# A new static order of the work items on four engines

**Profile.** The page is one execution under the profiler, slowest core; times in us unless marked ns, Lnnn a source line. Parts: engine busy times, 40 slices in busy tenths (PEclk is TensorE's granted clock), DMA queues, the critical chain, the costliest instruction groups (busy, mean ns, idle before and its releaser), DMA issues.

```text
span 117.0 us, 3182 instructions; the slowest of 8 cores (116.6 to 117.0 us)
## 1 busy us (share of the span) xinstructions
PE 107.7 (92%) x1122; PEld 85.8 (73%) x1122; DVE 79.7 (68%) x221; ACT 87.5 (75%) x217; POOL 78.5 (67%) x87
## 2 busy tenths in 40 slices
PE   5999999999997999999899999989699999989780
PEld 4665756767896878789788888769488977878650
DVE  1439896992966855599739955895992184555762
ACT  4044699499796799929997999899849979982440
POOL 0507999999999998789848993995999102501200
PEclk9999999999999999999999999999999999999998
DMA  3799995310000001200000004000000021000010
GB/s 70 170 282 305 306 284 177 109 34 0 8 0 0 6 0 42 49 6 3 0 0 6 0 3 91 8 0 0 0 6 0 0 59 38 0 22 6 3 45 22
DMA packets 3887, 6.32 MB, mean 54 GB/s; under 512 B 558, under 2 KB 1966, under 8 KB 3872
## 3 DMA queue, kind: packets, MB, share of 16 engines
q1 hardware_dynamic: 3872, 6.12, 18.9%
HBM read 4.79 MB, written 0.26 MB: 43 GB/s over the span
## 4 chain that ended last, share of the span: by engine, by line
PE 42%; POOL 29%; ACT 10%; DVE 9%; issue 7%; DVEq 0%; ACTq 0%; POOLq 0%
PE psum L1136 6%; POOL k_rnorm L455 6%; POOL q_rnorm L461 6%; PE psum L915 4%; POOL qa L467 4%; POOL ka L486 4%; POOL ka L480 3%; PE psum L1067 3%; ACT prob L584 3%; PE psum L950 3%; POOL qa L473 3%; PE psum L1084 3%; PE psum L1046 2%; PE psum L1075 2%; POOL wqkv_lo L449 2%
## 5 line engine op out<-in xcount | busy, mean ns | idle before, releaser
L584 ACT ACTIVATE prob<-psum,nmax 128x128 f32<-128x128 f32 x64 | 17.5, 387 | 1.7 <-DVE nmax L787 1.5
L455 POOL TENSOR_TENSOR k_rnorm<-k_ssq_c,minus_half 128x8 f32<-128x8 f32 x8 | 13.1, 1643 | 6.7 <-DVE k_ssq_c L748 6.7
L1136 PE MATMUL psum<-hnT,w_sb 128*114 128x128 f32 (+1 forms) x96 | 13.8, 280 | 0.7 <-ACT hnT L608 0.7
L461 POOL TENSOR_TENSOR q_rnorm<-q_ssq_c,minus_half 128x8 f32<-128x8 f32 x8 | 13.2, 1645 | 0.1
L1136 PEld LDWEIGHTS psum<-hnT,w_sb 128*114 128x114 f32 (+1 forms) x96 | 11.5, 178 | 2.0 <-ACT hnT L608 1.2
L945 PE MATMUL psum<-wqkv_sb,hT 128*128 128x512 f32 x24 | 12.4, 609 | 0.0
L440 POOL TENSOR_SCALAR var_eps<-mean_var 128x1 f32<-128x1 f32 x12 | 2.7, 222 | 14.4 <-DVE mean_var L699 14.4
L620 ACT ACTIVATE gl<-psum,b_sb 114x128 f32<-114x128 f32 (+1 forms) x24 | 8.5, 367 | 4.5 <-PE psum L1136 4.2
L467 POOL TENSOR_TENSOR qa<-qa,qb 128x512 f32<-128x512 f32 x8 | 10.2, 1270 | 1.9 <-DVE qb L771 1.9
L787 DVE TENSOR_REDUCE nmax<-psum 128x4 f32<-128x512 f32 x16 | 10.4, 681 | 1.0 <-PE psum L1037 1.0
L836 DVE SCALAR_TENSOR_TENSOR hidT<-psum,b_sb,gl 114x128 f32<-114x128 f32 (+1 forms) x24 | 7.9, 345 | 3.8 <-ACT gl L620 3.5
(11 more groups left out here) (130 smaller groups left out, 303.2 us busy)
## 6 DMA issues: line engine op xcount, KB each, us to landing
wqkv_sb<-in_wqkv SPq DMA_DIRECT2D x6, 256.0 KB, 9.5
v_mid<-v_sb SPq DMA_DIRECT2D x8, 130.0 KB, 2.3
w_sb<-in_w SPq DMA_DIRECT2D x1, 682.0 KB
wo_sb<-in_wo SPq DMA_DIRECT2D x1, 512.0 KB, 10.2
late_sb<-in_late SPq DMA_DIRECT2D x1, 450.5 KB, 9.1
decode_sb<-in_decode SPq DMA_DIRECT2D x1, 448.0 KB, 7.2
rotate_sb<-in_rotate SPq DMA_DIRECT2D x2, 192.0 KB, 5.2
w_sb<-in_w SPq DMA_DIRECT2D x1, 342.0 KB
```

The source lines that it names most:

```text
L455: pool.tensor_tensor(k_rnorm[:, n % NT, :], k_ssq_c[:, n % 2], minus_half[:], ALU.pow).then_inc(k_rnorm_ready, 1)
L461: pool.tensor_tensor(q_rnorm[:, n % NT, :], q_ssq_c[:, n % 2], minus_half[:], ALU.pow).then_inc(q_rnorm_ready, 1)
L584: ins = act.activation(prob[:, n % 2, e, j * P:(j + 1) * P], S[e][:, j * P:(j + 1) * P], ACT.Exp, bias=nmax[:, n % 2, e, j:j + 1])
L1136: ins = pe.matmul(bank[0:H, cols], w1_sb[:, l, f], hnT[:, n % 2], start=True, stop=True)
```

**Timings so far.**

| what | before |
|---|---|
| time, median of 3 runs | 119.48 us (119.25 to 119.98) |
| span of the profiled execution, first to last instruction | 117.0 us (slowest core; cores 116.6 to 117.0) |
| PE busy | 107.7 us, 92% |
| ACT busy | 87.5 us, 75% |
| DVE busy | 79.7 us, 68% |
| POOL busy | 78.5 us, 67% |
| POOL busy, 10 to 40 us | 29.2 of 30 us |
| PE busy, 50 to 100 us | 47.3 of 50 us |
| ACT busy, 40 to 50 us and 50 to 60 us | 9.64 and 7.61 of 10 us |
| table loads on ACT | 10 of 1.28 us |
| chain that ended last | PE 42%, POOL 29%, ACT 10%, DVE 9%, issue 7% |

**Computes.**

```python
xn = layernorm(x)
# branch s: causal attention over the 256 tokens of a sequence
q = xn @ w_dec
a = softmax(where(j < i, q @ xn.T, -inf))              # row 0 keeps entry 0
s = tanh(concat([xn, a @ xn]) @ w_out.T + b_out)
# branch g: two layers, 8 heads of 64, local windows of 64 with one window of look-back
h = xn
for l in range(2):
    q, k, v = split(shift_token(h) @ wqkv[l], 3)
    q, k = l2norm(q) * q_scale[l], l2norm(k) * k_scale[l]
    q, k = rotary_xpos(q, k)
    h = h + local_attention(8 * q, k, v) @ wo[l]
    t = layernorm(shift_token(h)) * ln_g[l] + ln_b[l]
    a, g = split(t @ w1[l] + b1[l], 2)
    h = h + (a * gelu(g)) @ w2[l] + b2[l]              # 341 hidden features
out = x + s * silu(h)
```

**Patch.** Only the numbers in `ORDER` change. No instruction, operand, shape or semaphore is touched; the items of PE, ACT, DVE and POOL are issued in another sequence, and the DMA queue's sequence stays. Products that write the same PSUM bank keep their sequence among each other. The numbers of the old and the new table are places in two different sequences, so only their order within a table says something. Some of the lines:

```diff
--- before.py
+++ after.py
@@ -48,92 +48,92 @@
 ORDER = {
-        "keep_busy": [1, 2, 3, 4, 5, 6, 7, 8, 9, 11, 12, 14, 17, 19, 20, 21, 24, 25, 27, 30, 31, 32, 33, 36, 37, 39,
-        40, 41, 42, 43, 44, 46, 47, 48, 50, 51, 58, 59, 64, 65, 73, 74, 82, 83, 85, 87, 88, 123, 124, 125],
-        "x_transpose": [26, 49, 95, 105, 258, 315, 374, 427],
-        "k_project": [34, 66, 107, 159, 266, 330, 387, 447],
-        "q_project": [53, 89, 115, 142, 270, 326, 390, 435],
...
-        "k_transpose": [121, 164, 202, 262, 332, 392, 454, 488],
-        "scores": [133, 175, 212, 284, 343, 412, 460, 495],
-        "p_transpose_even": [152, 197, 231, 316, 378, 442, 476, 520],
...
-        "apply_values": [169, 216, 275, 339, 401, 466, 493, 536],
-        "output": [193, 245, 296, 359, 431, 484, 508, 553],
...
-        "up": [221, 226, 242, 280, 290, 293, 335, 337, 354, 395, 397, 410, 490, 492, 504, 534, 539, 549, 551, 557,
-        562, 581, 583, 585],
-        "down": [250, 301, 363, 420, 514, 565, 570, 593],
...
-        "exp_table": [423],
...
-        "exps_even": [141, 191, 220, 305, 366, 432, 470, 513],
-        "exps_odd": [146, 198, 227, 311, 370, 437, 475, 519],
...
-        "tanh": [468, 507],
-        "o_copy": [187, 237, 291, 355, 426, 480, 505, 550],
...
-        "gelu": [235, 241, 246, 285, 294, 298, 347, 349, 358, 402, 405, 413, 494, 497, 509, 541, 544, 552, 555, 561,
-        567, 584, 587, 591],
...
-        "k_rope": [57, 93, 126, 228, 304, 357, 399, 462],
-        "k_sums": [45, 114, 147, 181, 273, 342, 394, 456],
...
-        "q_sums": [67, 110, 151, 172, 278, 340, 411, 445],
...
-        "q_clip": [71, 118, 156, 176, 282, 344, 418, 449],
-        "q_rope": [62, 103, 132, 207, 287, 334, 419, 450],
...
-        "split_weights": [201, 247, 268],
-        "k_sum": [63, 135, 190, 240, 318, 368, 407, 477],
-        "k_inverse": [56, 144, 180, 230, 279, 356, 400, 463],
-        "q_inverse": [96, 127, 161, 211, 288, 346, 421, 452],
-        "q_sum": [69, 117, 167, 218, 295, 341, 429, 458],
...
+        "keep_busy": [1, 2, 3, 4, 5, 6, 7, 8, 9, 10, 12, 13, 16, 19, 20, 21, 22, 25, 27, 29, 30, 31, 33, 37, 38, 40,
+        41, 44, 45, 47, 49, 50, 51, 53, 55, 57, 61, 63, 83, 84, 95, 96, 98, 99, 101, 105, 106, 107, 124, 133],
+        "x_transpose": [26, 48, 100, 122, 254, 308, 374, 431],
+        "k_project": [34, 67, 111, 171, 262, 327, 387, 448],
+        "q_project": [42, 77, 118, 156, 264, 323, 392, 440],
...
+        "k_transpose": [125, 167, 209, 275, 331, 385, 454, 492],
+        "scores": [135, 184, 218, 285, 348, 406, 462, 497],
+        "p_transpose_even": [153, 203, 257, 318, 380, 435, 481, 516],
...
+        "apply_values": [175, 222, 282, 344, 403, 466, 504, 531],
+        "output": [199, 243, 304, 365, 427, 494, 523, 548],
...
+        "up": [225, 229, 236, 277, 280, 292, 337, 342, 357, 398, 400, 417, 476, 484, 490, 533, 542, 546, 558, 564,
+        567, 578, 581, 583],
+        "down": [247, 299, 367, 424, 508, 561, 576, 593],
...
+        "exp_table": [32],
...
+        "exps_even": [146, 198, 250, 310, 369, 429, 470, 507],
+        "exps_odd": [152, 205, 260, 324, 386, 436, 474, 512],
...
+        "tanh": [185, 345],
+        "o_copy": [194, 237, 301, 358, 419, 485, 519, 545],
...
+        "gelu": [230, 235, 242, 286, 289, 298, 351, 352, 363, 411, 412, 421, 483, 496, 501, 537, 547, 549, 562, 569,
+        573, 582, 585, 588],
...
+        "k_rope": [43, 81, 131, 187, 272, 364, 396, 461],
+        "k_sums": [68, 114, 123, 206, 296, 346, 402, 472],
...
+        "q_sums": [59, 119, 138, 176, 283, 333, 405, 455],
...
+        "q_clip": [60, 128, 154, 191, 293, 338, 413, 460],
+        "q_rope": [62, 102, 148, 170, 279, 339, 416, 450],
...
+        "split_weights": [240, 246, 273],
+        "k_sum": [56, 139, 195, 231, 281, 370, 404, 468],
+        "k_inverse": [91, 149, 182, 253, 312, 362, 409, 479],
+        "q_inverse": [66, 132, 173, 219, 295, 340, 418, 463],
+        "q_sum": [72, 121, 165, 208, 288, 347, 426, 457],
...
 }
```

More of the change, by code:

```diff
@@ L50 @@
 ORDER = {
-        "keep_busy": [1, 2, 3, 4, 5, 6, 7, 8, 9, 11, 12, 14, 17, 19, 20, 21, 24, 25, 27, 30, 31, 32, 33, 36, 37, 39,
-        40, 41, 42, 43, 44, 46, 47, 48, 50, 51, 58, 59, 64, 65, 73, 74, 82, 83, 85, 87, 88, 123, 124, 125],
-        "x_transpose": [26, 49, 95, 105, 258, 315, 374, 427],
-        "k_project": [34, 66, 107, 159, 266, 330, 387, 447],
-        "q_project": [53, 89, 115, 142, 270, 326, 390, 435],
-        "dec_tokens": [68, 148],
-        "dec_query": [77, 131],
-        "v_project": [61, 101, 136, 234, 310, 371, 403, 471],
@@ L59 @@
[L59 to L62, removed]
-        "k_transpose": [121, 164, 202, 262, 332, 392, 454, 488],
-        "scores": [133, 175, 212, 284, 343, 412, 460, 495],
-        "p_transpose_even": [152, 197, 231, 316, 378, 442, 476, 520],
-        "p_transpose_odd": [155, 205, 232, 319, 382, 451, 481, 527],
-        "apply_values": [169, 216, 275, 339, 401, 466, 493, 536],
@@ L68 @@
-        "output": [193, 245, 296, 359, 431, 484, 508, 553],
-        "shift": [200, 254, 306, 367, 438, 511, 523, 560],
-        "norm_transpose": [214, 272, 325, 386, 464, 526, 543, 575],
-        "up": [221, 226, 242, 280, 290, 293, 335, 337, 354, 395, 397, 410, 490, 492, 504, 534, 539, 549, 551, 557,
-        562, 581, 583, 585],
-        "down": [250, 301, 363, 420, 514, 565, 570, 593],
-        "keep_busy_late": [588, 589, 592, 595],
-        "exp_table": [423],
-        "round_weights": [171, 243, 253],
@@ L77 @@
[L77 to L88, removed]
@@ L89 @@
-        "exps_even": [141, 191, 220, 305, 366, 432, 470, 513],
-        "exps_odd": [146, 198, 227, 311, 370, 437, 475, 519],
-        "p_copy_even": [160, 204, 251, 324, 389, 448, 485, 525],
-        "p_copy_odd": [163, 210, 264, 333, 393, 455, 487, 532],
-        "tanh": [468, 507],
-        "o_copy": [187, 237, 291, 355, 426, 480, 505, 550],
-        "norm_copy": [217, 276, 327, 388, 467, 529, 546, 578],
-        "gelu": [235, 241, 246, 285, 294, 298, 347, 349, 358, 402, 405, 413, 494, 497, 509, 541, 544, 552, 555, 561,
@@ L97 @@
-        567, 584, 587, 591],
[L98 to L102, removed]
-        "k_rope": [57, 93, 126, 228, 304, 357, 399, 462],
-        "k_sums": [45, 114, 147, 181, 273, 342, 394, 456],
-        "k_clip": [54, 139, 157, 223, 277, 352, 398, 461],
-        "q_sums": [67, 110, 151, 172, 278, 340, 411, 445],
-        "dec_bias": [84, 162],
@@ L135 @@
-        "in_aggregate": [13, 18, 75, 81],
-        "ffn_aggregate": [206, 261, 312, 373, 443, 516, 530, 564],
+        "keep_busy": [1, 2, 3, 4, 5, 6, 7, 8, 9, 10, 12, 13, 16, 19, 20, 21, 22, 25, 27, 29, 30, 31, 33, 37, 38, 40,
[3 more added lines that the diff above has]
+        "q_project": [42, 77, 118, 156, 264, 323, 392, 440],
@@ new lines @@
+        "dec_tokens": [65, 142],
+        "dec_query": [73, 140],
+        "v_project": [58, 89, 147, 215, 309, 376, 420, 471],
+        "dec_scores": [86, 161],
+        "dec_transpose": [110, 179],
+        "q_transpose": [103, 151, 197, 239, 315, 361, 445, 482],
+        "dec_context": [127, 192],
+        "k_transpose": [125, 167, 209, 275, 331, 385, 454, 492],
+        "scores": [135, 184, 218, 285, 348, 406, 462, 497],
+        "p_transpose_even": [153, 203, 257, 318, 380, 435, 481, 516],
@@ new lines @@
+        "p_transpose_odd": [163, 212, 269, 334, 395, 452, 488, 521],
+        "apply_values": [175, 222, 282, 344, 403, 466, 504, 531],
+        "output": [199, 243, 304, 365, 427, 494, 523, 548],
+        "shift": [207, 251, 313, 371, 438, 511, 538, 556],
+        "norm_transpose": [221, 271, 330, 391, 464, 527, 553, 572],
+        "up": [225, 229, 236, 277, 280, 292, 337, 342, 357, 398, 400, 417, 476, 484, 490, 533, 542, 546, 558, 564,
+        567, 578, 581, 583],
+        "down": [247, 299, 367, 424, 508, 561, 576, 593],
@@ new lines @@
+        "keep_busy_late": [536, 587, 589, 591],
+        "exp_table": [32],
+        "round_weights": [137, 177, 186],
+        "token_shift": [28, 52, 104, 126, 259, 314, 379, 434],
+        "k_square": [39, 75, 120, 180, 268, 343, 393, 453],
+        "dxw_copy": [69, 150],
+        "q_square": [46, 85, 134, 162, 270, 328, 401, 446],
+        "dq_copy": [80, 143],
+        "dec_masks": [70],
+        "v_copy": [64, 108, 164, 232, 317, 383, 442, 498],
+        "win_masks": [87],
+        "dec_exps": [94, 174],
@@ new lines @@
+        "dpT_copy": [116, 188],
+        "q_copy": [112, 160, 201, 255, 322, 373, 451, 489],
+        "k_copy": [130, 172, 214, 278, 336, 390, 458, 495],
+        "exps_even": [146, 198, 250, 310, 369, 429, 470, 507],
+        "exps_odd": [152, 205, 260, 324, 386, 436, 474, 512],
+        "p_copy_even": [158, 211, 265, 332, 397, 449, 491, 524],
+        "p_copy_odd": [168, 216, 276, 341, 399, 456, 493, 526],
+        "tanh": [185, 345],
+        "o_copy": [194, 237, 301, 358, 419, 485, 519, 545],
@@ new lines @@
+        "norm_copy": [223, 274, 335, 394, 467, 529, 555, 575],
```

(38 more changed lines are left out.)

**Predicted.** POOL was taken to set the pace until about 47 us, then nearly full PE with ACT close. Sum: 119.48 - 0.95 - 1.0 + 0.3 + 0.4 = 118.2 us, range 116.2 to 121.2 us.

**After the run.** Run time went up by 5.0%.

The changed kernel takes 125.61 us (median of 4 runs, 125.15 to 126.00) against 119.37 us before (119.24 to 119.98): ratio 1.050, 95% interval 1.0454 to 1.0546, or 6.2 us more. I had forecast 118.2 us.

The account below looks back on a forecast made before the run.

Parts of the forecast that it names:

- Two more table loads: ACT, tiles 0 to 2: splitting the gelu groups adds two 1.28 us loads; waits absorb 2.30 of 2.56, leaving +0.3 us.
- First gain: PE: tile 4's K and Q projections go ahead of tile 3's key transpose, which waits for POOL; about -0.95 us.
- Second gain: Late on ACT: an oT copy and a tanh no longer stand ahead of the last tile's exponentials; -1.0 us.
- POOL's start: POOL's first item, a sum, needs rotated keys and the inverse norm behind it needs Q; up to 0.4 us more.
- The way to slower: Both loads fall where ACT is busy, reach PE whole, and gains vanish: 122.0 us; chance of slower 0.28.

Follow-up runs that it names:

- the front alone: New order for places 1 to 215 (to about 38 us), old order for the rest, against the kernel before: 121.18 us against 119.11, ratio 1.0175.

**Why the prediction was wrong.**

**Main cause.** The kernel became 6.2 us slower because the new order makes engines, which issue strictly in their order, stand at items whose inputs come late, in four stretches. On a core at full clock the four delays are 1.3, 1.8, 1.0 and 1.5 us, 5.6 in all.

- The new order of the first 38 us alone cost 2.1 us (ratio 1.0175). POOL, which has no slack there, waits 1.03 us near 11 us. With that wait undone in the changed kernel it waits 1.43 us near 21 us, and nothing is gained.
- Between 42 and 55 us PE waits 1.20 us for tile 0's third up product. Before, the transposes of tile 2's probabilities, a V projection and the query transposes stood ahead of that product, and PE had no wait there. In a kernel with the new order in front and the old one from 38 us on it has none either. That PE's order is the cause of this step is read from the traces; no run put PE's order back by itself.
- Moving one 0.2 us instruction that fetches the exponentials' table, alone, cost 2.6 us (1.0215, 1.0126 to 1.0304), of which 1.3 us at full clock. Putting it back in the changed kernel gave 0.9 us at full clock and 1.6 by the medians.
- The new order behind 84 us alone cost 1.6 us (1.0128).

The parts don't simply add up, and they don't come apart: with the start, three moves of the middle, the fetch and the whole tail undone together, the kernel was still 4.5 us slower than the one before (1.0415, 1.0324 to 1.0506), and its full-clock cores by over 4. There PE waits 2.17 us at the third up product. What the rest of the new order up to 84 us costs item by item stays open.

**Two more table loads, of whose 2.56 us waits were to absorb 2.30.** This step failed. The number of loads doesn't tell the cost: with ten loads as before, one of them moved, the kernel took 2.6 us more, and with tile 2's exponentials put early in the changed kernel, which saves both added loads, nothing was gained. In all six waits ahead of a load after 40 us, ACT first waited for the activation's input and then ran the load. So the idle time in front of it absorbs nothing: after the change 6.4 us of waits stand ahead of 11 loads, before 0.3 us ahead of 8. What the two added loads cost by themselves stays open. The Trainium skill, "ScalarE: Activation LUTs", section "Step-by-step: what each stage is for", says that the compiler puts the load right before the activation that needs it. The traces agree: every load here directly precedes its activation on ACT. I had the row of the tiny exponential in the diff and read over it; it was there to take a load during a wait of 1.60 us for PE. The sum had no term for it.

**First gain, 0.95 us from tile 4's projections ahead of tile 3's key transposes.** The swap happened and gained nothing. The 0.95 us was the products' own time, which a swap doesn't remove; what could be won was PE's wait for the transposes, and that was 0.16 us. The step also rested on tile 0's FFN being finished earlier; its down projection ended at 46.26 us in place of 45.53 (core 0). The transposes then also stood behind tile 2's late exponentials (they end at 49.57 us in place of 41.28), and started at 50.89 us in place of 46.78.

**Second gain, 1.0 us from an oT copy and a tanh taken out of ACT's way.** The size on ACT was nearly right: with the new order behind 84 us alone, tile 7's exponentials came 0.9 us earlier relative to their surroundings. It was given back, since the oT copy was itself in the chain: tile 7's values wait for tile 6's output. The step that failed was to count an item that moves behind another as removed, without asking who waits for it.

**POOL's start, up to 0.4 us.** Right engine, too small: the front alone cost 2.1 us. The 0.4 us had no row behind it. POOL's first item starts nearly when it did (9.51 us against 9.43); it is the next one that waits 1.03 us for the query sums, and a later one has a wait of its own.

**The way to slower, 122.0 us.** It named the loads, but as busy time on a full engine, at 2.56 us in all. The measured 125.6 us lies beyond it, since it had neither the front, nor PE's wait in the centre, nor the moved fetch, nor the tail in it.

**The clock.** No term of the sum had it. In the changed kernel's profile six cores end between 122.2 and 122.7 us, and the two whose mean clock was 0.98 at 123.7 and 123.8 us, so about 1.1 us of the slowest core's time goes with its lower clock.

**What to carry to other kernels.**

With a static order, price a move by its wait: for each moved item ask when its input is ready, what stands behind it on that engine, who waits for it, and whose wait it used to fill. An item that only moves behind another isn't removed. Keep a table load, or anything else that runs after a wait, in front of that wait by a tiny instruction with no late input, and look for such instructions in a diff before counting loads. A reordering is joint over all engines: here, undone for a few items on ACT, DVE and POOL with PE's order kept, it moved the wait and didn't remove it.

**What the hardware showed that I had not expected.**

A change of table costs 1.30 us from the load's start to the next activation, with no gap on either side, as these lines of ACT's timeline after show (51.92 + 0.63 = 52.55 us, then 52.57, then 53.87):

```profile
51.92 0.63 ACT L575 ACTIVATE kT<-psum 128x512 f32<-128x512 f32 x1
52.57 1.28 ACT L620 ACT_TABLE_LOAD   x1
53.87 0.62 ACT L620 ACTIVATE gl<-psum,b_sb 114x128 f32<-114x128 f32 x2
```

The Trainium skill, "ScalarE: Activation LUTs", section "What ACT_TABLE_LOAD costs", has the same 1283 ns for the load and adds a drain of about 1380 ns, 2.66 us in all. Here the drain doesn't show, and the measurement decides.

The granted clock of TensorE falls on some cores and not on others, with the same program and nearly the same busy time. The view of windows, changed kernel, from 80 to 90 us, first core 4 and then core 0, which differ from 85 us on (columns: stretch, its length, then busy us and instructions of PE, weight loads, DVE, ACT, POOL, then granted clock, DMA share, GB/s):

```profile
80.00:85.00 5.00, 3.51 (x26) 2.95 (x25) 3.03 (x9) 3.89 (x12) 4.28 (x5) 0.98 0.00 0
85.00:90.00 5.00, 4.22 (x18) 3.18 (x17) 3.34 (x8) 3.78 (x8) 2.59 (x4) 0.68 0.00 0
```

```profile
80.00:85.00 5.00, 3.50 (x26) 3.08 (x26) 3.01 (x9) 4.02 (x12) 4.09 (x5) 1.00 0.00 0
85.00:90.00 5.00, 3.79 (x53) 2.91 (x52) 3.50 (x8) 3.50 (x7) 3.31 (x4) 1.00 0.01 3
```

Both cores had PE busy 3.5 of 5 us around the new wait at 81 us. Behind it core 4 fell to half clock for part of the next stretch (0.68 in the mean; 1.2 of 2.4 GHz while it lasts) and core 0 did not. So a wait can cost its own length and, on some cores, more: after the fetch had been moved alone, core 0 kept its clock and was 1.3 us longer than before (118.2 us), two cores with a mean clock of 0.986 ended at 120.0 and 120.1 us, and the kernel took 2.6 us more. The Trainium skill, "TensorE: Matmul & The Clock Gate", section "What's actually happening", ties the granted clock to how busy TensorE has been; the fall right behind a wait agrees with that, and no run here shows why cores with equal waits differ.
